# One first-pass step fewer in every second unit of a two-pass attention, and first-pass loads moved in the queue

## What was changed

`order_a` now leaves out one more slot at group 9 of a unit where the next boundary would otherwise find no bank beside the old context. This shifts the parity of the steps, so that 14 of the 15 boundaries move instead of 10; the last boundary doesn't. Six steps are left out in this way, in units 2, 4, 6, 8, 10 and 12, and run in the first groups of the last unit instead. No work is dropped. In the last pair the first projection goes from group 19 to 21 and the turn of the normalised tiles from 25 to 26. On the queue, the load of the first-pass stacks of the next pair is issued right behind the loads of the maxima of the running unit.

```diff
@@ order_a
                 for half in range(2):
                     u, at = divmod(n, GROUPS)
+                    old = ctx_bank[-1]
+                    to_next = 2 * (GROUPS + 1 - at) - half
+                    beside = [min(abs(old - bank) for bank in banks) == 1 for banks in slots]
+                    if (at, half) == (CATCH_UP, 0) and not beside[(a + to_next) % 2] and u < LAST_MOVE:
+                        continue
                     if u and (at, half) == (1, 0):
                         lo, hi = slots[a % 2]
-                        old = ctx_bank[-1]
-                        if abs(old - hi) == 1 and a < ALL_A:
+                        if abs(old - hi) == 1 and u <= LAST_MOVE:
                             ctx_bank.append(lo)
                             slots[a % 2], moved[u] = sorted((old, hi)), a
-                        elif abs(old - lo) == 1 and a < ALL_A:
+                        elif abs(old - lo) == 1 and u <= LAST_MOVE:
                             ctx_bank.append(hi)
@@ during(i), the queue
-                last = isinstance(i, int) and i + 1 >= PAIRS
-                last2 = isinstance(i, int) and i + 2 >= PAIRS
+                last = is_last_pair(i)
                 if not is_first(i):
                     store_ctx(i - 1, 1)
                     load_b(i, 1)
                     load_v(i, 1)
                     load_m(i, 0, 1)
+                    if not last:
+                        load_a(i + 1, 0)
                     load_sums(i - 1)
                 load_m(i, 1, 0)
                 if not is_first(i):
                     store_rsum(i - 1)
                     load_ctx(i - 1)
-                if not last:
-                    load_a(i + 1, 1)
                 if last:
                     load_cn(0)
...
                 load_m(i, 1, 1)
+                if not last:
+                    load_a(i + 1, 1)
                 if not is_first(i):
                     store_ctx_n(i - 1)
                 if not last:
                     load_m(i + 1, 0, 0)
-                if not last2:
-                    load_a(i + 2, 0)
@@ constants
+CATCH_UP, LAST_MOVE = GROUPS // 2 + 1, UNITS - 2
-PROJECT_AT, TURN_AT = (19, 27), 25
+PROJECT_AT, TURN_AT = (21, 27), 26
```

## What the kernel has to compute

```python
x = hidden_states                        # (4, 1024, 128) f32
xn = layernorm(x)
x = x + attn0(xn) + ffn0(xn)             # 16 query heads of 8, one shared K and V head
xn = layernorm(x)
x = x + attn1(xn) + ffn1(xn)             # linear attention, cumulative sums, 64 heads of 2

def attn0(xn):
    q = ((xn @ Wq.T + bq) * 8 ** -0.5).reshape(4, 1024, 16, 8)
    k, v = xn @ Wk.T, xn @ Wv.T + bv     # (4, 1024, 8)
    probs = softmax(einsum('bthd,bsd->bhts', q, k))
    return einsum('bhts,bsd->bthd', probs, v).reshape(4, 1024, 128) @ Wo.T + bo
```

## The kernel as it stood

| | |
|---|---|
| median of three runs | 822.96 us (822.64 to 822.96) |
| profiled execution: time, span | 822.88 us, 821.1 us |
| busy PE, DVE, ACT, POOL | 98%, 91%, 83%, 23% of the span |
| busy in maxima (L1036, 512 instructions) | 585.3 us |
| busy in exponentials (L902, 1024 instructions) | 548.9 us |
| chain that ended last | PE 74%, DVE 17%, ACT 4% |
| granted TensorE clock | full in every slice |

### Its profile

One profiled execution on the slowest core, in us unless ns is written; L12 is line 12 of the kernel. 1 busy time (PEld: TensorE's weight loads), 2 busy tenths in 40 slices (PEclk: granted clock), 3 DMA queues, 4 the chain that ended last, 5 costly groups with the idle time before them and its releaser, 6 DMA issues.

```text
span 821.1 us, 17852 instructions
## 1 busy us (share of the span) xinstructions
PE 804.5 (98%) x7076; PEld 278.8 (34%) x7076; DVE 750.8 (91%) x913; ACT 685.0 (83%) x1258; POOL 188.4 (23%) x197
## 2 busy tenths in 40 slices
PE   8999999999999999999999999999999999999998
PEld 6553442222222222222222222222222223365565
DVE  7959989999999999999999999999999974699986
ACT  3764369999999999999999999999999988867762
POOL 3655540000000010011001000100110011297676
PEclk9999999999999999999999999999999999999999
DMA  4264231212221241313123130403232021111000
GB/s 145 55 146 105 56 76 26 51 25 54 53 65 38 43 100 23 69 43 75 26 54 85 31 76 18 102 2 76 53 65 43 12 75 32 43 39 52 26 26 27
DMA packets 38028, 45.43 MB, mean 55 GB/s; under 512 B 14580, under 2 KB 27124, under 8 KB 36408
## 3 DMA queue, kind: packets, MB, share of 16 engines
q1 hardware_dynamic: 36792, 42.25, 22.4%
q10 hardware_dynamic: 1152, 2.04, 0.8%
HBM read 26.15 MB, written 13.63 MB: 48 GB/s over the span
## 4 chain that ended last, share of the span: by engine, by line
PE 74%; DVE 17%; ACT 4%; POOL 2%; issue 1%; DMA 1%; POOLq 0%; SPq 0%; DVEq 0%; ACTq 0%
PE ps L1408 29%; PE ps L1391 26%; DVE negmax L1036 12%; PE ps L1236 7%; PE ps L1368 4%; PE ps L1248 3%; POOL arena L668 1%; PE ps L1508 1%; ACT probs L902 1%; POOL arena L728 1%; DVE probs L982 1%; PE ps L1333 1%; DVE stats L967 1%; PE ps L1225 1%; PE ps L1478 1%
## 5 line engine op out<-in xcount | busy, mean ns | idle before, releaser
L1036 DVE TENSOR_REDUCE negmax<-ps 128x1 f32<-128x1024 f32 x512 | 585.3, 1212 | 26.8 <-PE ps L1368 26.7
L902 ACT ACTIVATE probs<-ps 128x512 f32<-128x512 f32 x1024 | 548.9, 596 | 33.4 <-PE ps L1391 12.3
L1408 PE MATMUL ps<-probs,v_st 128*32 128x256 f32 x4096 | 327.0, 391 | 3.9 <-ACT probs L902 3.7
L1391 PE MATMUL ps<-qb,kb 50*128 50x512 bf16 x1024 | 311.8, 381 | 0.2
L1368 PE MATMUL ps<-ka,qa 48*128 48x512 bf16 x980 | 301.0, 381 | 0.4
L1408 PEld LDWEIGHTS ps<-probs,v_st 128*32 128x32 f32 x4096 | 80.7, 108 | 216.3 <-ACT probs L902 203.4
L1391 PEld LDWEIGHTS ps<-qb,kb 50*128 50x128 bf16 x1024 | 64.8, 93 | 213.5 <-ACT probs L902 192.0
L379 POOL CAST nm_parts<-nm_turned 128x32 bf16<-128x32 f32 x30 | 6.9, 228 | 474.6 <-DVE nm_turned L1045 474.6
L1236 PE MATMUL ps<-xnT,wT 128*128 128x512 f32 x192 | 93.5, 613 | 1.6 <-ACT arena L812 0.9
L1368 PEld LDWEIGHTS ps<-ka,qa 48*128 48x128 bf16 x980 | 58.9, 93 | 23.8 <-issue 16.3
L1236 PEld LDWEIGHTS ps<-xnT,wT 128*128 128x128 f32 x192 | 32.8, 189 | 43.9 <-issue 25.8
(11 more groups left out here) (113 smaller groups left out, 488.2 us busy)
## 6 DMA issues: line engine op xcount, KB each, us to landing
qa<-q_near SPq DMA_DIRECT2D x16, 256.0 KB, 4.1
qb<-q_near SPq DMA_DIRECT2D x16, 256.0 KB, 4.3
v_st<-arena SPq DMA_DIRECT2D x16, 256.0 KB, 4.0
qb<-nm_parts SPq DMA_DIRECT2D x256, 1.0 KB, 1.7
c_scr<-ctx_raw SPq DMA_DIRECT2D x16, 256.0 KB, 2.0
xres<-_attn_hidden_states_dram SPq DMA_DIRECT2D x8, 256.0 KB, 8.2
qa<-q_far SPq DMA_DIRECT2D x16, 128.0 KB, 4.2
qb<-q_far SPq DMA_DIRECT2D x16, 128.0 KB, 4.4
```

The costliest lines, as they stand in the source:

```text
L902: nc.scalar.activation(probs[:, g % 2, k, :], ps[:, b_bank(g, k), :], ACT.Exp).then_inc(exp_done, 1)
L1036: nc.vector.tensor_reduce(negmax[:, par, h // (HPG // 2), h % (HPG // 2), tt:tt + 1], ps[:, lo:hi + 1, :], AX.XY, ALU.max, negate=True).th ...
L1391: nc.tensor.matmul(ps[:, b_bank(g, k), :], kb[rows, par, kt * P:(kt + 1) * P], qb[rows, par, 4 * slot + k, :], start=True, stop=True).then ...
L1408: last = nc.tensor.matmul(ps[32 * q:32 * q + 32, ctx_bank[u], cols], v_st[:, par, kt, slot, :], probs[:, g % 2, q, cols], start=(u_g == 0 ...
```

## Timing with the edit

New time over old: 0.9956, so close to no change.

The changed kernel takes 819.18 us (818.62 to 819.43, five runs), the kernel before 822.69 us on the same chip; the ratio is 0.9956, 95% interval 0.9943 to 0.9968. That is 3.5 us less; the profiled span went from 821.1 to 817.4 us. The number of instructions is the same, 17852.

A forecast was written before the change was run, and what follows sets the result against it. The prediction took three engines to run almost evenly in the attention loop, with VectorE falling behind slowly. It summed 823.0 - 3.0 - 2.2 + 0.4 + 0.4 + 0.3 = 818.9 us and predicted 818.8, between 816.6 and 820.8 us.

The forecast's parts named there:

- The boundaries: Attention loop: four boundaries whose context matmuls wait for the copy become moved ones, 4 x 0.75, 3.0 us less.
- The slots left out: Mid-unit: six steps left out let VectorE catch up and recover part of TensorE's 5.1 us of waiting, 2.2 us less.
- leaving out the steps' matmuls: First-pass matmuls overlap second-pass scores on other rows, so omitting them was claimed to save TensorE nothing.
- the low side: Attention loop: if VectorE alone set the pace, six steps of 1.14 us would all come off, giving 816 us.
- The late maxima: Last units' second half: maxima come some four groups later, 9.3 us against eight half groups of 8.9; stall 0.4 us.
- the six steps that move there: Last unit: six steps move in, where the exponentials set the pace; 0.4 us more.
- the first projection of the output: Last unit, group 21: the projection may wait for its load, 0.3 us more.
- The strongest other side: Late maxima in several units and a waiting projection cost some 7 us against 5.2 gained: 825 us; chance of slower 0.06.
- the moved loads: Load queue: the moved loads were said to have a whole unit of room; no cost was put.

## Review

### Why the prediction was right, and where a step missed

**The main cause.** The kernel took 3.5 us less, 819.18 for 822.69 us, because its attention loop gained 5.0 us in units 1 to 12 (439.40 to 434.40 us between the starts of the same context matmuls). That came in two nearly equal parts. Four boundaries no longer hold the context matmuls until ScalarE has copied the old context; with four boundaries kept where they are and everything else as changed, units 1 to 12 took 2.5 us more and the kernel 821.6 us. And six units have one maximum fewer, just ahead of the reciprocal that VectorE does in group 9; with a spare maximum of the same size in each of those slots, units 1 to 12 took 2.2 us more and the kernel again 821.6 us. The two add to 4.7 us of the 5.0; no run accounts for the other 0.3. Of the gain, 1.2 us were given back in unit 14, by maxima that came late for the last unit, 0.1 in unit 13 and 0.2 in unit 15, which leaves 3.5 us. The profiled spans differ by 3.7; the other 0.2 us lie ahead of the loop, where profiles of one kernel and another differ by as much.

**The boundaries: the mechanism held, the size was a little high.** The prediction took 0.75 us for each of four boundaries, 3.0 us. It gave no working for it; 0.75 is what the traces have for the long half group (two exponentials, eight context matmuls) behind a boundary that stays, 1.85 us against 1.10, and the idle time that it named was 0.67. It took the boundary that moves as free. There ScalarE still has the copy of 0.59 us to do, and the two half groups behind it take 1.20 to 1.23 and 1.15 us, about 0.15 us over the pace. The difference is 0.6 us per boundary, 2.4 us in all; kept boundaries cost 2.5. The Trainium skill, "PSUM — Partial Sum Buffer", in the section on bank collisions, says that the hardware doesn't arbitrate or stall when two engines access one bank in the same 32 partitions, and that semaphores have to keep them apart. The traces agree with such a guard: where the bank stays, the copy began at 227.65 us and the new context matmuls at 228.79; where it moves, the copy began at 227.16 and they at 227.43, in another bank. The guard is needed for the data too, since the new context overwrites what the copy reads, and no run here lets the two overlap in one bank.

**The slots left out: 2.2 us predicted, 2.2 measured in the loop, and the size was luck.** The prediction drew it, without a working, from the 5.1 us for which TensorE's first pass waited for maxima. That total only fell to 3.5 us, by 1.6. What the rows show is more exact. Each even unit has a reciprocal of 0.54 us on VectorE in group 9, and before the change the half group behind it took 1.54 us, once 1.61. With the slot in front of it left out, VectorE was idle for 0.68 us, the reciprocal came 0.36 us earlier (both read in unit 2), the half group took 1.28 us, once 1.37, and four half groups ran at 1.10 to 1.11 instead of 1.13. That is 0.35 to 0.44 us per unit, six times. The prediction also said that leaving out the steps' matmuls saves TensorE nothing. That held: with the spare maximum in their place, but without the matmuls, unit 4 took the 36.53 us of the kernel before.

**Not the whole of VectorE's work.** On the low side the prediction had six maxima of 1.14 us all coming off, 816 us. VectorE is 92% busy, and the steps left out weigh 6.9 us, but the spare maxima brought back only 2.2 to 2.4. Of the 1.14 us left out in a unit, 0.68 became idle time of VectorE, which ended when TensorE's next first-pass scores were there; these come at TensorE's pace of 1.10 us per half group.

**The late maxima: the mechanism was named, in the wrong half and too small.** The prediction expected the second half of the last units' maxima to arrive late, behind eight small loads (it calls them stores) that it took from one row at 4.98 us, and put 0.4 us for the stall. The wait of 1.11 us was for the first half of the last unit. Its transpose came 7.3 us later in unit 14 than before (26.75 us into it for 19.47), 8.2 us ahead of the scores that used its maxima. The eight small loads behind it then took 6.02 us to issue. That 1.0 us over the 4.98 is nearly all of the wait: in four traces with the transpose at the same place, the half group that waits grew with the issuing, from 1.78 us at 5.52 to 2.30 us at 6.03. The second halves arrived in time for the half groups at which they were due, which took 1.12 us in unit 13, 1.13 in unit 14 and 1.10 in unit 15. With the transpose one step earlier the wait vanished, and unit 14 took 1.0 us less. The Trainium skill, "DMA: Bandwidth & Descriptors", under the heading that issuing engines are not separate DMA queues, says that the time on the sequencer to initiate a DMA is usually small relative to the DMA itself. Here it is not: for a load of 1 KB it was mostly 0.59 us, of a median of 1.7 us from issue to landing, and with eight in a row issuing took 6.02 of the 8.2 us from the transpose to the scores. The measurement decides.

**The last unit.** 0.4 us were put for the six steps that move there. Its first nine half groups took 1.10 to 1.11 us with them: less than 0.1. That the first projection of the output, in the last unit, would wait for its load was put at 0.3 us. The load landed at 674.77 us and the projection began at 674.83; the half group took 2.38 us where it took 2.19 before, 0.2.

**The strongest other side.** For 825 us the maxima would have had to be late in several units and the projection late too. They were late in one. How near the deadline is, the changed kernel with the old order of the load queue showed: unit 13 then had to wait 1.49 us for the second half's maxima, and unit 13 took 1.2 us more. So the moved loads, which the prediction had only called safe, are a needed part of the change. Over the whole kernel the old order cost 1.6 us in executions at the full granted clock (820.8 us) and 2.9 us by the medians (822.1 us), since six of its ten executions had a lower one; whether the old order brings the lower clock is not shown.

### What to carry to other kernels

Price a wait that is removed against what the same place costs without it, not against the steady pace: the stall was 0.75 us, the boundary that replaced it still cost 0.15. Work taken off an engine that is nearly full isn't worth its duration: six maxima of 1.14 us were worth 2.2 us, most of it where they preceded something irregular on that engine (here a reciprocal that came once in two units). No run left one out elsewhere, so what another place would give is not known. When work slides later in a software pipeline, compute the deadline of every product of it, each half and each unit, with the time to issue all its small DMAs one after the other, and take the longest issue time in the trace and not that of one row; the first to miss was not the one that looked last. When times scatter, look at the granted clock of each execution before the cause is sought in the kernel.

### What the runs showed that was not expected

- The issuing of eight loads of 1 KB falls into two ranges. In the changed kernel, from unit 2 on, 12 sets took 4.94 to 5.01 us and 16 took 5.35 to 6.17. In each of the 16, one or two of the eight issues took 0.92 to 1.67 us, and the others about 0.59. What holds up the one was not tried.
- With the old queue order the same kernel scattered over 3.6 us (820.48 to 824.06) in ten executions, against 0.7 us for the two others that ran ten times. The times fall into groups by the mean granted clock: 820.5 to 821.1 us at 1.000, 822.0 to 822.7 at 0.998, 824.1 at 0.996. The one longer execution of the kernel with the early transpose (819.50 us, the other three at most 818.44) also had 0.998. What lowered the clock has no trace.
